# Axial attention block: the place of two query evacuations among the evacuations of the weighed values on ScalarE

**Profile.** One profiled execution on the slowest core, in us unless ns is written; L12 is line 12 of the kernel. 1 busy time (PEld: TensorE's weight loads), 2 busy tenths in 40 slices (PEclk: granted clock), 3 DMA queues, 4 the chain that ended last, 5 costly groups with the idle time before them and its releaser, 6 DMA issues.

```text
span 1761.7 us, 53397 instructions
## 1 busy us (share of the span) xinstructions
PE 1733.1 (98%) x18224; PEld 1583.7 (90%) x18224; DVE 1539.8 (87%) x2558; ACT 1220.3 (69%) x2396; POOL 712.5 (40%) x568
## 2 busy tenths in 40 slices
PE   8989999999999999999999999999999999999999
PEld 7778999999999999999999999999999999999888
DVE  7999889888888888888888989888888988888875
ACT  6777677776767677676767777676767777676732
POOL 2423434344343434344343434444343434434343
PEclk9999999999999999999999999999999999999999
DMA  5111121212121121212112121212112121212111
GB/s 150 38 44 50 59 68 57 68 47 78 47 68 51 57 68 52 73 47 78 47 57 62 57 68 52 73 47 73 48 58 66 57 68 47 78 47 74 49 63 42
DMA packets 62337, 107.24 MB, mean 61 GB/s; under 512 B 8528, under 2 KB 42320, under 8 KB 62288
## 3 DMA queue, kind: packets, MB, share of 16 engines
q1 hardware_dynamic: 62144, 106.56, 19.4%
q10 hardware_dynamic: 144, 0.02, 0.0%
HBM read 80.86 MB, written 25.69 MB: 60 GB/s over the span
## 4 chain that ended last, share of the span: by engine, by line
PE 92%; DVE 6%; issue 1%; ACT 0%; POOL 0%; DVEq 0%; POOLq 0%; ACTq 0%
PE ps_mlp L394 12%; PE ps_mlp L396 12%; PE ps_mlp L395 12%; PE ps_s L454 11%; PE ps_z L524 10%; PE ps_z L494 9%; PE ps_s L394 6%; PE ps_z L526 5%; PE ps_s L396 5%; PE ps_s L395 5%; PE ps_z L472 4%; DVE z_parts L1005 1%; DVE score L969 1%; DVE prob L990 1%; PE ps_z L394 1%
## 5 line engine op out<-in xcount | busy, mean ns | idle before, releaser
L1195 POOL TENSOR_TENSOR x_lo<-xs,x_hi 128x448 fp32r<-128x448 f32 x112 | 134.1, 1197 | 478.4 <-DVE x_hi L954 469.2
L767 ACT ACTIVATE z_parts<-ps_z 128x448 fp32r<-128x448 f32 x448 | 206.4, 546 | 108.1 <-PE ps_z L494 106.3
L732 ACT ACTIVATE u<-ps_s,u_bias 128x448 f32<-128x448 f32 x442 | 268.8, 651 | 15.6 <-PE ps_s L396 15.6
L1005 DVE TENSOR_TENSOR z_parts<-ps_z,z_parts 128x448 fp32r<-128x448 f32 x448 | 247.3, 612 | 0.9 <-ACT z_parts L767 0.9
L1200 POOL TENSOR_TENSOR xt_lo<-xt,xt_hi 128x512 fp32r<-128x512 f32 x112 | 186.1, 1663 | 138.2 <-ACT xt_hi L744 138.2
L524 PE MATMUL ps_z<-z_parts,o_hi 128*128 128x448 f32 x896 | 220.5, 368 | 5.6 <-DVE z_parts L1005 5.6
L454 PE MATMUL ps_s<-xs,u 128*56 128x56 f32 x7168 | 209.0, 216 | 0.7 <-ACT u L732 0.7
L454 PEld LDWEIGHTS ps_s<-xs,u 128*56 128x56 f32 x7168 | 194.4, 132 | 8.0 <-ACT u L732 1.1
L1250 POOL TENSOR_TENSOR hid_lo<-hid,hid_hi 128x448 fp32r<-128x448 f32 x100 | 115.6, 1156 | 196.0 <-DVE hid_hi L1059 196.0
L394 PE MATMUL ps_s<-x_hi,u_lo 128*128 128x448 f32 x442 | 172.7, 391 | 9.7 <-ACT u L732 5.8
L524 PEld LDWEIGHTS ps_z<-z_parts,o_hi 128*128 128x128 f32 x896 | 163.2, 188 | 20.7 <-issue 9.2
(11 more groups left out here) (158 smaller groups left out, 4590.2 us busy)
## 6 DMA issues: line engine op xcount, KB each, us to landing
xs<-xseq SPq DMA_DIRECT2D x112, 224.0 KB, 2.7
xt<-xtok SPq DMA_DIRECT2D x224, 112.0 KB
out<-net SPq DMA_DIRECT2D x106, 224.0 KB, 2.0
x_tail<-xtail SPq DMA_DIRECT2D x52, 448.0 KB, 3.5
out<-u SPq DMA_DIRECT2D x6, 224.0 KB, 1.9
xs<-xtail SPq DMA_DIRECT2D x2, 448.0 KB, 3.4
xt<-xtail SPq DMA_DIRECT2D x2, 448.0 KB, 3.8
ay<-wq SPq DMA_DIRECT2D x2, 256.0 KB, 3.9
```

The source lines that it names most:

```text
L732: nc.scalar.activation(u[:, :, h, :], bank[:, 0:BLK].rearrange("p (s i) -> p s i", i=L), ACT.Identity, bias=u_bias[:, br, h:h + 1]).then_i ...
L767: nc.scalar.activation(weighed(z_hi, buf, 2 * hs + kk, sq), weighed_ps(kk, sq), ACT.Copy).then_inc(made, 1)
L1005: nc.vector.tensor_tensor(weighed(z_lo, buf, 2 * hs + kk, sq), weighed_ps(kk, sq), weighed(z_hi, buf, 2 * hs + kk, sq).bitcast(F32), ALU.s ...
```

**Timings so far.**

| | before |
|---|---|
| median of 3 runs | 1764.71 us (1763.72 to 1765.18) |
| profiled execution, its own time | 1764.42 us |
| span in the profile | 1761.7 us |
| TensorE matmul busy | 1733.1 us (98%) |
| VectorE busy | 1539.8 us (87%) |
| ScalarE busy | 1220.3 us (69%) |
| GpSimd busy | 712.5 us (40%) |
| chain that ended last | TensorE 92%, VectorE 6%, issue 1% |

**Reference program.**

```python
def _mha(x, qw, qb, kw, kb, vw, vb, pw, pb, rel):
    q = _conv1x1(qw, qb, x)...            # 4 heads of 128, sequences of 56
    k = _conv1x1(kw, kb, x)...
    v = _conv1x1(vw, vb, x)...
    att = jnp.einsum('bhndi,bhndj->bhnij', q, k) * HD ** (-0.5)
    att = jax.nn.softmax(att + bias[None, None], axis=-1)
    out = jnp.einsum('bhnij,bhndj->bhnid', att, v)
    return _conv1x1(pw, pb, out) + x
...
ax, ay = jnp.split(x, 2, axis=1)
ax = _mha(ax, ...)
ay = _mha(ay.transpose(0, 1, 3, 2), ...).transpose(0, 1, 3, 2)
net = _conv1x1(cp_w, cp_b, jnp.concatenate([ax, ay], axis=1))
net = net * ls1[None] + x
h = jax.nn.gelu(_conv1x1(m1_w, m1_b, net), approximate=False)
out = _conv1x1(m2_w, m2_b, h)
return out * ls2[None] + net
```

**Change tried.**

`z_out` evacuates one quad (`kk`) a call in place of both, and in each half ScalarE takes queries 0 and 1 between the two quads. Nothing is added or removed; no other engine's list is touched.

```diff
-            def z_out(s, hs, buf):
-                for kk in range(2):
-                    act.wait_ge(z_done, 2 * s + kk + 1)
-                    if known(s):
-                        act.wait_ge(o_done, 2 * s)
-                    for sq, made in ((0, z0_out), (1, z1_out)):
-                        nc.scalar.activation(weighed(z_hi, buf, 2 * hs + kk, sq), weighed_ps(kk, sq),
-                                             ACT.Copy).then_inc(made, 1)
+            def z_out(s, hs, buf, kk):
+                act.wait_ge(z_done, 2 * s + kk + 1)
+                if known(s):
+                    act.wait_ge(o_done, 2 * s)
+                for sq, made in ((0, z0_out), (1, z1_out)):
+                    nc.scalar.activation(weighed(z_hi, buf, 2 * hs + kk, sq), weighed_ps(kk, sq),
+                                         ACT.Copy).then_inc(made, 1)
...
                 s = 2 * q
-                z_out(s, 0, buf)
+                z_out(s, 0, buf, 0)
                 if later is not None:
                     query_out(s + 2, 0, later[0])
                     query_out(s + 2, 1, later[0])
+                z_out(s, 0, buf, 1)
                 exps(s + 1)
...
                 s = 2 * q + 1
-                z_out(s, 1, buf)
+                z_out(s, 1, buf, 0)
                 if later is not None:
                     query_out(s + 2, 0, later[0])
                     query_out(s + 2, 1, later[0])
+                z_out(s, 1, buf, 1)
                 if c is not None:
```

**Predicted.** TensorE was taken to set the pace from 145 to 1600 us, giving 0 us there; in ten early attention halves, some 1 us returned and up to 1 us lost sum to about 0: 1764.4 us, between 1761.5 and 1767.5.

**Effect.** New time over old: 1.0035, so close to no change.

The kernel with the change takes 1771.84 us (median of 6 runs, 1769.78 to 1772.88) against 1764.95 us for the kernel before (median of 6 runs, 1763.72 to 1768.70). The ratio is 1.0035, 95% interval 1.0026 to 1.0045, which is 6.2 us of 1765; the medians themselves lie 6.9 us apart.

The account below looks back on a forecast made before the run.

Parts of the forecast that it names:

- 0 us for the long stretch from 145 to 1600 us: Loop, 145 to 1600 us: TensorE sets the pace and waits almost nowhere for ScalarE's moved work, so 0 us.
- ScalarE's later outputs slip by well under a microsecond and have slack.: Long stretch, 145 to 1600 us: ScalarE's outputs come later by well under a microsecond, with slack, costing 0 us.
- The early phases: First five phases, ten halves of attention alone: at most 1 us returned, up to 1 us lost, sum about 0.
- TensorE's waits for query 0's evacuation would shrink: Early halves: 5.3 us of waits in 11 places come back, as query 0 leaves PSUM some 0.4 us earlier.
- the exponential would end about when VectorE reaches the row sums: Early halves: slack of 0.73 us just used up, VectorE losing 0 to 0.1 us per half, up to 1 us.
- the sum is 0 to 1 us either way: Ten early halves: say 1 us returned from VectorE's idle time against up to 1 us lost, about 0.
- TensorE's waits for the probabilities, which were to grow in exchange: Early phases: 5.6 us in 10 places; TensorE, once ahead, waits that much longer because VectorE keeps its length.
- The rival named for the slower side: Ten early halves: exponential 0.5 us later than estimated, VectorE waits in all, 1769.7 us; chance of slower 0.15.
- The rival that TensorE's 5.3 us come back whole: Early phases: TensorE's waits for query 0's evacuation are fully regained, 1759.4 us; chance of faster 0.15.

**Why the prediction was wrong.**

The prediction said no change, 1764.4 us, with 0 us for the long stretch from 145 to 1600 us. The time rose by 0.35%, or 6.2 us.

**The main cause.** In each first half ScalarE, after the first quad, now stands idle 0.49 us until TensorE has finished query 0, and the exponential behind it slips by 0.72 us. ScalarE's list is in order and nearly full until it copies the projection out of PSUM in four evacuations, so the first of these starts 0.51 us later and the second, for which VectorE waits, 0.28 us later. VectorE starts its addition 0.29 us later and hands that on to the low part of the probabilities and to the scores behind it. TensorE waits for both in the second half that follows, which gets 0.27 us longer: once in two phases, 5.9 us in all between 205 and 1588 us. Set matmul group by matmul group against the kernel before, two phases differ there and nowhere else by more than 0.015 us. In the weight loads' list of waits it stands as 24 waits of 0.26 us for the low part, 6.2 us. Only one half in four pays. It is the one in which the projection goes to the column branch: VectorE's addition starts 0.50 us after the end of the second evacuation there and 0.15 us in the row branch, and each of its additions takes 0.37 us in place of 0.27, in both kernels. Behind the row branch VectorE still stands idle 0.32 us ahead of the low part (0.44 before), so the slip is absorbed. Why the column branch hands over later is not shown.

With the new order in the second halves alone the kernel took 1763.81 us and had no such waits; in the first halves alone it took 1771.83 us. With the queries behind three evacuations in place of two, so that the idle time is filled, two phases took 61.16 us as before (61.41 with the change). With eight one-column copies put into the old order, which make ScalarE slip by 0.75 us, 25 such waits appeared, and the time, 1767.92 us, was 6.3 us above that with four copies, whose slip of 0.38 us was absorbed.

**The step that failed: "ScalarE's later outputs slip by well under a microsecond and have slack."** The slip was sized about right (0.72 us); the slack was never read from a row. It was taken for granted, and with it the 0 us for the long stretch, because TensorE's matmuls were busy 1450.22 of 1455 us and hardly any wait stood in the list. But VectorE idled 1.49 us just before the addition, waiting for ScalarE, and ran without a pause from there to the low part that TensorE needs: the path ScalarE, VectorE, TensorE had no slack in the kernel before. The old trace shows it: from the first matmul of the weighed values to query 0 it is 1.53 us in the other second half and 1.79 us in this one, where query 0 starts 0.14 us after VectorE's scores are added. The busy share of 99.7% hid that, because each matmul's modelled length (0.27 us, where the next starts 0.11 us later) covers a gap of 0.16 us. The Trainium skill's page "Perfetto Trace Analysis", section "Identifying the Most-Contended Engine", says that matmul busy share is no good measure of how near a kernel is to its limit, as matmuls are pipelined, and points to the busy share of the weight loads. This trace agrees: from 145 to 1600 us the weight loads' busy time fell from 1333.78 to 1328.35 us and the new waits stand in their list (6.2 us), while the matmuls stayed busy 1448.50 us (1450.22 before).

**The early phases: right in the sum.** The prediction held that TensorE's waits for query 0's evacuation would shrink without VectorE's length changing, that the exponential would end about when VectorE reaches the row sums, and that the sum is 0 to 1 us either way. The waits shrank from 5.3 to 2.4 us and not to nothing, as ScalarE takes query 0 0.29 us earlier in place of the 0.4 estimated (1.43 us behind the first evacuation, 1.72 before). TensorE's waits for the probabilities, which were to grow in exchange, fell from 5.6 to 4.1 us. In an early half after the change ScalarE did this (start, length, us):

```profile
69.41 0.98 ACT L766 ACTIVATE z_parts<-ps_z 128x448 fp32r<-128x448 f32 x2 [1.73 <-issue]
70.84 1.23 ACT L732 ACTIVATE u<-ps_s,u_bias 128x448 f32<-128x448 f32 x2 [0.45 <-PE ps_s L396]
71.97 0.97 ACT L766 ACTIVATE z_parts<-ps_z 128x448 fp32r<-128x448 f32 x2
72.82 0.96 ACT L751 ACTIVATE expd<-score 120x896 f32<-120x896 f32 x1
```

and VectorE this:

```profile
71.77 2.21 DVE L1006 TENSOR_TENSOR z_parts<-ps_z,z_parts 128x448 fp32r<-128x448 f32 x4
73.90 1.08 DVE L980 TENSOR_REDUCE row_sum<-expd 120x16 f32<-120x896 f32 x1
```

The idle time was 0.45 us for the 0.4 estimated, the exponential ended at 73.78, and the row sums started at 73.90, right behind the low parts: nothing lost in this half. An idle time of the same size, 0.49 us, is the loss in the loop. Over all ten halves the sum of about 0 held: a kernel that differs from the change only behind these phases (the low part of the probabilities moved ahead of a hidden tile's high part), and whose clock did not fall in them, was 0.4 us ahead of the kernel before at their end (135.77 against 136.17 us). But it is made of two parts that the prediction did not tell apart: with the new order in the second halves alone TensorE was there at 134.31 us, in the first halves alone at 137.68 us (with one fall of the clock).

**The rivals.** The rival named for the slower side, VectorE waiting for the exponential in ten early halves (1769.7 us), came within 2.1 us of the measured time, but by another mechanism and in another stretch: in the early half above nothing was lost to the exponential, and the loss stands in the loop. The rival that TensorE's 5.3 us come back whole (1759.4 us) didn't happen. The granted clock, whose mean was 0.997 in the profiled execution, moves the time but is not the cause: at a mean of 1.0 the new order in the first halves alone took 1770.52 us, the kernel before 1763.53 to 1764.32 us.

**What to carry to other kernels.**

Before an instruction is put in front of others in an in-order list, ask whether its input is there yet: if not, everything behind it in the list comes later by the idle time, and an engine that is busy 69% of the time can be on the critical path in one half of a period. Idle time by itself is no loss: in the second halves of the loop ScalarE now idles 0.24 and 0.65 us for query 0 and nothing is lost. Slack is read at the place, by following what the moved instructions release (here ScalarE's evacuation, VectorE's idle time before it, VectorE's unbroken run, TensorE's next matmul), and by comparing start-to-start distances of the same matmuls in different halves; the busy shares and lists of waits here did not show the 0.1 to 0.2 us that TensorE already lost. If an instruction is to move ahead, move it only as far as its input allows: one evacuation later, the idle time and the loop's loss were gone, though the whole kernel, at 1767.41 us, was no faster than before.

**What the runs showed that was not expected.**

ScalarE absorbed a slip of 0.38 us by added copies in the same place without any loss. There were 0.18 us to spare ahead of the projection's evacuations (from its last query at 749.17 us to `ay` at 749.86 it is 0.69 us, where 0.51 is usual), and the second of these evacuations, for which VectorE waits, followed the first by 0.32 us in place of 0.48, so that VectorE's addition came 0.01 us late. What ScalarE and these evacuations wait for in the kernel before is not shown. The change's slip of 0.72 us and that of the eight copies, 0.75 us, went through. And the kernel with four added copies is faster than the one before, 0.9977 (0.9968 to 0.9987), with 0.13 us less for two phases, in compression and MLP matmuls that the edit doesn't touch; the kernel with eight copies has the same savings in the same places, so they don't hang on how long ScalarE slips. They stay unexplained.
